# Expert weights w1 and b1 fetched block by block by DMA, scatter bounds kept in registers

**Trace summary.** One profiled execution on the slowest core, in us unless ns is written; L12 is line 12 of the kernel. 1 busy time (PEld: TensorE's weight loads), 2 busy tenths in 40 slices (PEclk: granted clock), 3 DMA queues, 4 the chain that ended last, 5 costly groups with the idle time before them and its releaser, 6 DMA issues.

```text
span 260.9 us, 5375 instructions
## 1 busy us (share of the span) xinstructions
PE 227.9 (87%) x1374; PEld 174.8 (67%) x1374; DVE 159.0 (61%) x590; ACT 143.3 (55%) x344; POOL 106.6 (41%) x183
## 2 busy tenths in 40 slices
PE   6889999999999999999999999871359999999910
PEld 5767666677676677676776675451358989988810
DVE  3586354768767768768558557245510688777720
ACT  2546565686685686686565556433001766766600
POOL 3840100501821721730701702605550477777770
PEclk9999999999999999999999999995559999999975
DMA  4999950101200201200211200200215454546200
GB/s 127 307 361 395 325 123 4 40 0 44 82 0 1 92 30 40 82 0 4 82 40 40 84 0 11 73 3 0 82 61 166 127 159 140 179 140 157 86 4 0
DMA packets 18760, 24.06 MB, mean 92 GB/s; under 512 B 4541, under 2 KB 14016, under 8 KB 18736
## 3 DMA queue, kind: packets, MB, share of 16 engines
q1 hardware_dynamic: 14672, 12.22, 16.4%
q0 software_dynamic: 4064, 11.56, 12.4%
HBM read 10.12 MB, written 12.01 MB: 85 GB/s over the span
## 4 chain that ended last, share of the span: by engine, by line
PE 60%; issue 13%; DVE 10%; POOL 8%; ACT 3%; DMA 1%; POOLq 1%; DVEq 0%; ACTq 0%
PE ps_u L941 18%; PE ps_s L916 17%; PE ps_t L928 9%; POOL out L451 5%; PE ps_s L887 3%; PE ps_m L971 3%; PE ps_m L953 2%; PE ps_m L879 2%; PE ps_m L965 2%; DVE probs L711 1%; DVE neg_max L520 1%; POOL rstd L353 1%; DVE probs L708 1%; POOL expert_rows L423 1%; PE ps_m L872 1%
## 5 line engine op out<-in xcount | busy, mean ns | idle before, releaser
L941 PE MATMUL ps_u<-probsT,values 128*128 128x512 f32 x128 | 65.6, 598 | 0.7 <-ACT probsT L773 0.7
L916 PE MATMUL ps_s<-keysT,qT 128*128 128x512 f32 (+1 forms) x192 | 54.2, 419 | 1.6 <-DVE keysT L495 1.1
L423 POOL DMA_INDIRECT expert_rows<-pay,position x32 | 32.2, 1007 | 49.7 <-DVE scan L641 40.8
L773 ACT COPY probsT<-ps_t 128x512 f32<-128x512 f32 x56 | 31.9, 585 | 31.3 <-PE ps_t L928 31.3
L764 ACT ACTIVATE probs<-ps_s,neg_max 128x1024 f32<-128x1024 f32 x32 | 35.8, 1118 | 20.9 <-DVE neg_max L520 10.5
L520 DVE TENSOR_REDUCE neg_max<-ps_s 128x1 f32<-128x1024 f32 x32 | 39.1, 1224 | 12.3 <-PE ps_s L916 11.5
L451 POOL DMA_INDIRECT out<-probs x39 | 38.0, 975 | 20.8 <-issue 11.2
L916 PEld LDWEIGHTS ps_s<-keysT,qT 128*128 128x128 f32 x192 | 34.9, 188 | 13.8 <-issue 5.3
L928 PEld LDWEIGHTS ps_t<-ident,probs 128*128 128x128 f32 x256 | 30.7, 140 | 14.8 <-issue 8.1
L928 PE MATMUL ps_t<-ident,probs 128*128 128x128 f32 x256 | 37.2, 273 | 0.0
L854 ACT ACTIVATE probs<-ps_s,probs 128x128 f32<-128x128 f32 x78 | 24.5, 365 | 13.7 <-PE ps_s L1069 13.7
(11 more groups left out here) (109 smaller groups left out, 284.8 us busy)
## 6 DMA issues: line engine op xcount, KB each, us to landing
probs<-expert_rows SPq DMA_DIRECT2D x39, 130.0 KB, 2.9
expert_rows<-pad_rows POOLq DMA_DIRECT2D x1, 2600.0 KB, 20.5
expert_rows<-pad_rows POOLq DMA_DIRECT2D x1, 2470.0 KB, 12.0
values<-xn SPq DMA_DIRECT2D x8, 256.0 KB, 2.3
w_sb<-in_L_ffn_w SPq DMA_DIRECT2D x1, 1024.0 KB, 20.2
w_sb<-in_L_ffn_w SPq DMA_DIRECT2D x2, 512.0 KB, 20.9
out<-probs POOLq DMA_INDIRECT x39, 2.3
x_all<-in_L_attn_x SPq DMA_DIRECT2D x2, 256.0 KB, 2.9
```

The source lines that it names most:

```text
L423: pool.indirect_dma_start(out=table[:, :], out_offset=bass.IndirectOffsetOnAxis(ap=position[:, s, j:j + 1], axis=0), in_=pay[:, s, j, :], ...
L773: act.copy(probsT[:, c % 2, :], ps_t[c % 2][:, :]).then_inc(pT_copied[c % 2], 1)
L916: last = pe.matmul(ps_s[j % 2][:, h * G:(h + 1) * G], qT[:, s, qh, j * P:(j + 1) * P], keysT[:, kh, bass.ds(b * N + h * G, G)], start=(n = ...
L941: pe.matmul(ps_u[:, :], values[:, c, :], probsT[:, c % 2, :], start=(c == 0), stop=(c == KC - 1)).then_inc(mixed, 1)
```

**Old kernel.**

- median of 3 runs: 262.96 us (262.52 to 264.24)
- profiled execution, its own time: 262.6 us
- its span: 260.9 us
- TensorE busy: 227.9 us (87%)
- VectorE busy: 159.0 us (61%)
- ScalarE busy: 143.3 us (55%)
- GpSimd busy: 106.6 us (41%)
- DMA, mean over the span: 92 GB/s

**Task.**

```python
x = x + attention(layernorm(x), Wq, Wk, Wv)            # x: (4, 1024, 128) f32
n = layernorm(x)
scores = softmax(n @ w_router + b_router)              # 8 experts
h = relu(n @ w1[e] + b1[e])                            # w1[e]: 128 x 256
y = h @ w2[e] + b2[e]                                  # w2[e]: 256 x 128, e = argmax(scores)
out = x + y * max(scores)
```

**Patch.** SyncE fetches each block's 128 x 258 slice of w1 and b1 with a DMA from the resident weights into one of four buffers, four blocks behind the load of the rows; VectorE's copy goes. The bounds of GpSimd's two kinds of scatter are put in registers once, and one semaphore increment ahead of each output scatter goes.

```diff
+    W1_RING, W1_LAG = 4, 4
-        block_w1 = [carve(H + HC) for _ in range(2)]
+        block_w1 = [carve(H + HC) for _ in range(W1_RING)]
-        b_w1 = sem("b_w1")
+        b_w1 = [sem(f"b_w1{n}") for n in range(W1_RING)]
...
+            sp.wait_ge(experts_in, 16 * (2 + 2 * HC))
...
-            for a in range(BLOCKS):
-                if a >= RING:
-                    sp.wait_ge(b_out[a % RING], 16 * (a // RING))
+            for a in range(BLOCKS + W1_LAG):
+                if a < BLOCKS:
+                    if a >= RING:
+                        sp.wait_ge(b_out[a % RING], 16 * (a // RING))
+                        apart(sp)
+                    sp.dma_start(block_in[a % RING], table_blocks[a, :, :]).then_inc(b_in[a % RING], 16)
+                m = a - W1_LAG
+                if m >= 0:
+                    expert = expert_of(sp, mybir.EngineType.SP, m)
+                    wait(sp, b_relu, m - W1_RING + 1)
                     apart(sp)
-                sp.dma_start(block_in[a % RING], table_blocks[a, :, :]).then_inc(b_in[a % RING], 16)
+                    sp.dma_start(block_w1[m % W1_RING],
+                                 w1_sb[:, bass.ds(expert, 1), :].rearrange("p a h -> p (a h)"))\
+                      .then_inc(b_w1[m % W1_RING], 16)
...
+            def kept_in_register(name, value):
+                register = pool.alloc_register(name)
+                pool.reg_mov(register, value)
+                return pool.snap(register)
+            last_place = kept_in_register("last_place", BLOCKS * P - 1)
+            last_token = kept_in_register("last_token", B * N - 1)
...
-                        bounds_check=BLOCKS * P - 1, oob_is_err=False).then_inc(rows_out[s], 16)
+                        bounds_check=last_place, oob_is_err=False).then_inc(rows_out[s], 16)
...
             for a in range(BLOCKS):
                 pool.wait_ge(b_done, a + 1)
-                apart(pool)
                 pool.indirect_dma_start(
...
-                    bounds_check=B * N - 1, oob_is_err=False).then_inc(b_out[a % RING], 16)
+                    bounds_check=last_token, oob_is_err=False).then_inc(b_out[a % RING], 16)
...
-            def weights_of(a, expert):
-
-                wait(dve, b_relu, a - 1)
-                dve.tensor_copy(block_w1[a % 2], w1_sb[:, bass.ds(expert, 1), :].rearrange("p a h -> p (a h)"))\
-                   .then_inc(b_w1, 1)
...
-            experts = [expert_of(dve, mybir.EngineType.DVE, 0)]
-            for a in range(BLOCKS + 3):
-                if a < BLOCKS:
-                    weights_of(a, experts[a])
-                if a >= 3:
-                    output_of(a - 3, experts[a - 3])
-                if a + 1 < BLOCKS:
-                    experts.append(expert_of(dve, mybir.EngineType.DVE, a + 1))
+            for a in range(BLOCKS):
+                output_of(a, expert_of(dve, mybir.EngineType.DVE, a))
...
-                                          ACT.Relu, bias=block_w1[a % 2][:, H + c:H + c + 1])
+                                          ACT.Relu, bias=block_w1[a % W1_RING][:, H + c:H + c + 1])
...
-                pe.wait_ge(b_w1, a + 1)
+                pe.wait_ge(b_w1[a % W1_RING], 16 * (a // W1_RING + 1))
```

More of the change, by code:

```diff
@@ L1065, in up @@
                 pe.wait_ge(b_xT, a + 1)
-                pe.wait_ge(b_w1, a + 1)
+                pe.wait_ge(b_w1[a % W1_RING], 16 * (a // W1_RING + 1))
                 wait(pe, b_relu, a - 1)
                 for c in range(HC):
-                    last = pe.matmul(ps_up(a)[:, c * P:(c + 1) * P], block_w1[a % 2][:, c * P:(c + 1) * P],
+                    last = pe.matmul(ps_up(a)[:, c * P:(c + 1) * P], block_w1[a % W1_RING][:, c * P:(c + 1) * P],
                                      block_T[a % 2], start=True, stop=True)
```

**Predicted.** The prediction took TensorE to bound the expert blocks at 1.17 us each: 3.8 us less there, 2.2 us more at the start, 0.5 us less in the routing's scatters, together 2.1 us less, 260.8 us; range 256.5 to 266.5 us.

**After the run.** Slower: a run takes 7.2% more time than it did.

| | before | after |
|---|---|---|
| median | 263.6 us | 282.86 us (282.13 to 283.54) |
| ratio, 95% interval | | 1.0716 (1.0682 to 1.0749) |
| profiled execution, its own time / span | 262.6 / 260.9 us | 282.13 / 280.4 us |
| TensorE busy | 227.9 us | 229.1 us |
| VectorE busy | 159.0 us | 146.9 us |

The kernel is 7.2% slower. Two numbers of GpSimd's scatters split the loss. The first output scatter starts at 207.39 us and the last at 273.15 us; before they started at 204.70 and 253.62 us. So the start is 2.7 us later, and the 38 steps between first and last take 1.730 us each instead of 1.287, which is 16.8 us. Together 19.5 us, the whole difference of the spans.

A forecast was written before the change was run, and what follows sets the result against it.

The forecast's parts named there:

- TensorE then limits: In the 39 expert blocks, TensorE's weight loads, 1.19 us a block, become the limit; 1.17 us a block taken, 3.8 us less.
- GpSimd's gap falls from 0.30 to 0.15 to 0.2 us: Between GpSimd's block scatters, a register move and a semaphore increment go, so a scatter starts every 1.12 to 1.17 us.
- VectorE freed of the copy: In each expert block VectorE loses its 0.45 us copy of w1 and then needs clearly under a microsecond.
- 2.2 us later start: Before block 0's first product, rows, SyncE's expert read and a w1 DMA of 2.3 us replace a 0.45 us copy.
- 0.5 us less in the routing's scatters: The last scatters of the routing lose a gap too, estimated at 0.5 us less.
- The way to the slower side, 267 us by landings of 4 us: Busy DMA engines and fetches behind waits make blocks 1.33 us, kernel 267 us; chance of over 1% slower 0.28.

**Why the prediction was wrong.**

The prediction was 260.8 us (256.5 to 266.5), the measured time 282.86 us. The main cause of the loss is SyncE's own instruction time. With the change SyncE issues two DMAs and reads one register for each block, 0.62 + 0.57 + 0.55 = 1.74 us, while the other engines need 1.27 us or less. 38 steps at 1.730 us instead of 1.287 are 16.8 of the 19.5 us. Runs: with the fetches added to the old kernel, where nobody reads them, it took 282.1 us; with the read of the expert taken from SyncE, so that it fetches one fixed slice with the same bytes, 270.4 us; with the same bytes of rows in half as many issues, 277.2 us; with a quarter of the fetch's bytes but all instructions, 279.2 us. The kernel before took 264.2 to 264.6 us beside them.

- **"TensorE then limits", 1.17 us a block.** This is the step that failed. The sum priced the fetch by its landing and by the DMA engines, and left out the engine that issues it. SyncE had issued one load for a block and was never a limit; no term said what a second issue and a register read cost it. TensorE's own pace, seen where slices were ready, was 1.07 to 1.17 us. The weight loads' sum of 1.19 us counted some time twice, as one group begins before the one ahead has ended (in the kernel before, 231.79 + 0.52 us is 232.31, and the next group starts at 232.23).
- **GpSimd's gap falls from 0.30 to 0.15 to 0.2 us.** Wrong too. With the GpSimd part of the change alone the kernel took 263.5 us beside 264.2, the gap stayed 0.30 us and the scatters 1.286 us apart. The register move stood in the shadow of the scatter in flight, 0.03 us in the middle of 0.97. With this term gone, GpSimd's 1.27 us would by my estimate have kept any gain of the blocks near nothing even with a free fetch; no run had one.
- **VectorE freed of the copy.** Right (159.0 to 146.9 us busy), but it bought nothing: VectorE had kept GpSimd's pace of 1.27 us with the copy, and SyncE now needs more than that.
- **2.2 us later start.** Right in kind, and near by size. Its rows give 2.3 - 0.45 = 1.85 us, and for the 0.35 us above that it named none. The first product started at 202.56 us instead of 200.69, 1.9 us later, and the first scatter 2.7 us later. The first block's second products stand in TensorE's order behind block 1's first ones, whose slice came with SyncE's next turn, 1.7 us on.
- **0.5 us less in the routing's scatters.** Not seen: they too follow each other with a gap of 0.30 us still, the last of them starts at 194.90 us as against 194.76, and SyncE's first load of rows at 197.49 us as against 197.26.
- **The way to the slower side, 267 us by landings of 4 us.** The right side, another mechanism. Landings were 2.0 and 2.3 us by the median, and a wait of SyncE's for a relu ended last only after a hole, at 214.48 and 230.47 us, where the fetches came 1.88 and 1.87 us apart instead of 1.74. With the read removed, at 1.28 us a block and DMA engines 0.80 busy, a scatter landed after 3.4 us and a fetch after 4.7, and GpSimd stood idle for 3.29 us. That the load of the DMA engines did it is not shown: with the read removed and a quarter of the fetch's bytes, at 0.65 busy, the same hole was there, 3.35 us, and that kernel took 268.7 us. What keeps both 4 to 6 us above the kernel before is the later start and such holes, whose cause stays open.

The Trainium skill, in "Perfetto Trace Analysis", section "What 'DMA-bound' means", names the issuing engine's sequencer as one of the things that a DMA-bound kernel can be bound on, and says that the issue's window in the profile is descriptor generation, not data movement. The trace agrees: the issue took 0.49 us for 129 KB and for 32 KB alike. The two issues fill 1.00 us of SyncE's 1.74 here; the rest is the read, the semaphore instructions and the steps between them. The Trainium skill, in "DMA: Bandwidth & Descriptors", section "Issuing engines are not separate DMA queues", says that issuing from several engines saves only the initiation time, which is usually small beside the transfer. Here it is 0.49 us beside a landing of 2.0 us, and it decides all the same, as issues follow each other one by one while transfers overlap. No run here issued the fetch from another engine.

**What to carry to other kernels.**

Price a moved piece of work on every engine that it touches, the issuing one too: for each repetition, add up its issues and register reads, with the semaphore instructions that go with them (here about 0.6 us for an issue and 0.55 us for a read), and compare that with the pace of the slowest engine. Moving a 0.45 us copy from an engine that follows the pace to a queue that then needs more than the pace is a loss, however well the transfer overlaps. A move or increment in front of a long instruction costs nothing if it runs beside the one before: look where it stands in time, not only that it stands in the gap's code.

**What the runs showed of the hardware.**

- The DMA of 128 rows took 0.32 us to issue when it stood alone (the kernel before, rows 1.3 us apart) and 0.51 us when it came 0.13 us behind the fetch's issue (the changed kernel). The fetch's took 0.49 us there, though it came 0.61 us behind the issue ahead, and as long with 32 KB as with 129 KB. Single issues took up to 1.77 us.
- The read of one number from on-chip memory into a SyncE register was not constant: 0.26 us in the kernel with 32 KB fetches, 0.35 us with 129 KB ones, 0.42 us in a stretch of the kernel that had both the fetches and VectorE's copy. Where SyncE sets the pace this goes straight into the time: 38 x 0.09 = 3.4 us between the first two. Bytes are not all that counts: VectorE's reads took 0.43 us by the median in the kernel before and 0.30 us in the changed one, which moves more.
- TensorE's clock fell after one idle stretch and not after another. In the kernel with the fixed expert it stood still for 2.3 us before 240.64 us, and the four passes of the next first products took 1.19 us instead of 0.68; the granted clock over the ten microseconds was 0.83, a part of them at 1.2 GHz instead of 2.4. In the changed kernel it stood still for 2.1 us before 210.90 us, and the next first products took 0.68 us, at a granted clock of 1.00. Two stretches of the kernel with the fixed expert (busy us of each engine, then the clock, the DMA engines' share and GB/s):

```profile
230.00:240.00 10.00, 7.67 (x60) 6.79 (x58) 4.51 (x14) 5.92 (x21) 7.56 (x9) 1.00 0.80 232
240.00:250.00 10.00, 9.16 (x62) 8.80 (x63) 3.86 (x12) 5.46 (x19) 5.21 (x6) 0.83 0.68 207
```
